# Units 0 to 3 of the first two batches ahead of turning the others, one load for identity and vectors, and past products with own tokens stationary

### What does this kernel compute?

```python
x = x + ssm(layernorm(x))
x = x + experts(layernorm(x))        # gated experts, chosen by token id
x = x + attention(layernorm(x))      # linear attention with a router

def ssm(x):                          # HID 512, 64 heads of 8, N 128, chunks of 128
    z, xBC, dt_raw = split(x @ W_in.T)
    xBC = silu(causal_conv(xBC, conv_w))          # 4 taps
    xs, Bc, Cc = split(xBC)
    dt = softplus(dt_raw + dt_bias)
    cum = cumsum(dt * -exp(A_log))
    y = sum over j <= i of (Cc[i] . Bc[j]) * exp(cum[i] - cum[j]) * dt[j] * xs[j]
    y = (y + D * xs) * silu(z)
    return rmsnorm(y) @ W_out.T
```

### Which lines change?

The identity matrix is no longer a load and tile of its own: it is the first 128 columns of `vecs`. The weights of xs tiles 1 and 2 come as one load ahead of x of batches 2 and 3, and tile 3 as another. On PE both first batches are turned together, then come units 0 and 1 of each and units 2 and 3 of the pair, and only then batches 2 and 3 are turned; units 4 and 5 move up as well. Batch 1 is normalised on DVE as the others are, and no longer by ACT with a shift. On DVE the taps of units 0 and 1 of batch 0 come ahead of the statistics of batches 2 and 3, those of batch 1 and of units 2 and 3 ahead of the own taps. The products of past with own tokens were 16 with 32 columns in two parts; they are 4 with the own tokens stationary and 224 columns, copied by ACT, turned by 2 PE transposes, and copied again. Some counts of the products of ones change. The diff, cut to its core:

```diff
-WARM_FRONT, WARM_LOAD = (6, 0), (3, 4, 3)
+WARM_FRONT, WARM_LOAD = (0, 4), (2, 2, 3)
...
@@ sync
             load(flat(x_all[:, 0, :, :], "p c d"), t["x_past"][0], in_x[0])
-            load(ident[:, :], t["ident"], in_ident)
+            load(vecs[:, :], t["vecs"], in_vecs)
             load(flat(x_all[:, 1, :, :], "p c d"), t["x_past"][1], in_x[1])
-            load(vecs[:, :], t["vecs"], in_vecs)
             load(flat(w_x[:, MB, :, :], "p k n"), t["w_b"], in_wb)
             load(flat(w_x[:, 0, :, :], "p k n"), t["w_0"], in_w0)
+            load(flat(w_x[:, 1:3, :, :], "p m k n"), t["w_1"], in_w1)
             for b in range(2, B):
                 load(flat(x_all[:, b, :, :], "p c d"), t["x_past"][b], in_x[b])
             load(flat(w_dt[:, :, :], "p k n"), t["w_dt"], in_dt)
-            load(flat(w_x[:, 1:MB, :, :], "p m k n"), t["w_1"], in_wx)
+            load(flat(w_x[:, 3, :, :], "p k n"), t["w_3"], in_wx)
...
@@ tensor
-            pe.wait_ge(in_ident, 16)
+            pe.wait_ge(in_vecs, 16)
             transpose_h(0)
+            transpose_h(1)
             keep_warm(WARM_LOAD[0], FIRST_WARM_BANK)
...
             first_channels(0, 0)
             pe.wait_ge(in_w0, 16)
             first_channels(1, 0)
-            keep_warm(WARM_LOAD[1], FIRST_WARM_BANK)
-            transpose_h(1)
             pe.wait_ge(hT_sb, 2)
             first_channels(0, 1)
             first_channels(1, 1)
+            pe.wait_ge(in_w1, 16)
+            past_channels(2)
+            past_channels(3)
             transpose_h(2)
+            keep_warm(WARM_LOAD[1], FIRST_WARM_BANK)
             transpose_h(3)
             keep_warm(WARM_LOAD[2], FIRST_WARM_BANK)
             step_sizes()
             pe.wait_ge(in_wx, 32)
             own_channels(0)
             own_channels(1)
-            past_channels(2)
+            past_channels(4)
             own_step_sizes()
-            past_channels(3)
+            past_channels(5)
             exponents()
-            past_channels(4)
...
             past_weights()
-            past_channels(5)
...
+            def past_products():
+                pe.wait_ge(xc_ready, MZ + 2)
+                pe.wait_ge(cb_own_sb, 1)
+                for b in range(B):
+                    rows = slice(b * OWN, (b + 1) * OWN)
+                    mm = pe.matmul(past_psum(rows, PAST), xc_own[:, MC, rows], xc[:, MB, b, :], start=True, stop=True)
+                mm.then_inc(cb_past_ps, 1)
...
             past_channels(7)
-            past_products(0)
             past_channels(8)
             past_by_token(4)
             level(2)
             past_channels(9)
-            past_products(1)
+            past_products()
             past_by_token(6)
+            past_products_by_token()
...
@@ scalar
             deviation(0)
+            deviation(1)
             turned(0)
-            deviation(1)
+            turned(1)
             act.wait_ge(in_vecs, 16)
             first_tap_of_first(0, 0)
-            act.wait_ge(shift_ready, 1)
-            for c in range(C):
-                ins = act.activation(x_all[:, 1, c, :], x_all[:, 1, c, :], ACT.Identity, scale=rs[:, 1, c:c + 1],
-                                     bias=shift[:, c:c + 1])
-            ins.then_inc(h_ready_act, 1)
-            deviation(2)
             first_tap_of_first(1, 0)
-            turned(1)
-            deviation(3)
-            turned(2)
             act.wait_ge(first_ps, 2 * FIRST)
             first_tap_of_first(0, 1)
             first_tap_of_first(1, 1)
+            deviation(2)
+            first_tap(2)
+            deviation(3)
+            turned(2)
             turned(3)
+            first_tap(3)
...
             own_first_tap(1)
+            first_tap(4)
...
-            first_tap(2)
             act.wait_ge(scanned, 2)
             act.activation(w_heads[:, :, 0:PAST], dta_from[:, :, 1:], ACT.Exp).then_inc(w_exp, 1)
-            first_tap(3)
+            first_tap(5)
...
-            first_tap(4)
             for group in range(2):
                 act.wait_ge(own_taps, 3 * HALO * (group + 1))
...
             act.activation(z[:, :], PS[:, 5, :], ACT.Silu).then_inc(z_sb, 1)
-            first_tap(5)
...
@@ vector
             token_stats(0)
+            token_stats(1)
             normalised(0)
-            token_stats(1)
+            normalised(1)
+            dve.wait_ge(in_vecs, 16)
+            tap_of_first(0, 0, 1)
+            tap_of_first(0, 0, 2)
+            tap_of_first(1, 0, 1)
+            tap_of_first(0, 0, 3)
+            tap_of_first(1, 0, 2)
+            tap_of_first(1, 0, 3)
             token_stats(2)
-            shifted(1)
             token_stats(3)
             normalised(2)
             normalised(3)
+            dve.wait_ge(past_taps[0], FIRST)
+            for tap in range(1, TAPS):
+                for n in range(FIRST):
+                    tap_of_first(n, 1, tap)
...
+            unit_tap(2, 1)
+            unit_conv(2)
+            unit_tap(3, 2)
+            unit_tap(3, 3)
             own_tap(0, 1)
...
-            unit_tap(2, 1)
-            unit_conv(2)
-            unit_conv(3)
+            unit_tap(4, 1)
             unit_conv(4)
```

More of the change, by code:

```diff
@@ L96, in shape_constants @@
     route[:, KD] = (k == j) - (k // QV == j // QV) / np.float32(QV)
-    return {"decay_masks": decay.reshape(P, -1), "cb_masks": cb.reshape(P, -1), "ident": np.eye(P, dtype=np.float32),
+    return {"decay_masks": decay.reshape(P, -1), "cb_masks": cb.reshape(P, -1),
             "heads": heads.reshape(P, -1), "lag_rot": lag_rot.reshape(P, -1), "route": route.reshape(P, -1)}
@@ L117, in decoder_layer @@
         w_dt, w_x, w_z = sb("w_dt", KD, H), sb("w_x", MX, KD, P), sb("w_z", KD, HID)
-        vecs = sb("vecs_sb", MX * TAPS + 2 + MZ + H)
+        vecs = sb("vecs_sb", P + MX * TAPS + 2 + MZ + H)
         w_out = sb("w_out_sb", MZ, D + 1)
-        ident, decay_m, cb_m = sb("ident_sb", P), sb("decay_m", NDECAY, OWN), sb("cb_m", NS + 1, P)
+        decay_m, cb_m = sb("decay_m", NDECAY, OWN), sb("cb_m", NS + 1, P)
         ids, experts_w = sb("ids_sb", P, dt=I32), sb("experts_w", E, KD, D)
@@ L124, in decoder_layer @@
         heads_m, lag_rot, route_m = sb("heads_m", KD + 1, P), sb("lag_rot_sb", B - 1, P), sb("route_m", KD + 1, P)
-        at = MX * TAPS
-        conv_w, dt_bias, a_log = vecs[:, 0:at].rearrange("p (m k) -> p m k", k=TAPS), vecs[:, at:at + 1], vecs[:, at + 1:at + 2]
+        at = P + MX * TAPS
+        ident, conv_w = vecs[:, 0:P], vecs[:, P:at].rearrange("p (m k) -> p m k", k=TAPS)
+        dt_bias, a_log = vecs[:, at:at + 1], vecs[:, at + 1:at + 2]
         norm_w, d_skip = vecs[:, at + 2:at + 2 + MZ], vecs[:, at + 2 + MZ:at + 2 + MZ + H]
-        st, mv, var_ln, rs, shift = sb("st", B, C, 6), sb("mv", B, C, 2), sb("var_ln", B, C), sb("rs", B, C), sb("shift", C)
+        st, mv, var_ln, rs = sb("st", B, C, 6), sb("mv", B, C, 2), sb("var_ln", B, C), sb("rs", B, C)
         mhalf, eps_col, one_col, ones = sb("mhalf", C), sb("eps_col", 1), sb("one_col", 1), sb("ones", P)
@@ L143, in decoder_layer @@
         cb_own, cbm, cb_diag, cbd, cb_past = sb("cb_own", P), sb("cbm", NS + 1, P), sb("cb_diag", P), sb("cbd", 1), \
-            sb("cb_past", B * C, OWN)
+            sb("cb_past", C, P)
+        cb_by_own = sb("cb_by_own", PAST)
         junk, coef, own_term = sb("junk", P), sb("coef", H), sb("own_term", HID)
@@ L179, in decoder_layer @@
         ones_set, hT_own_ready = sem("ones_set"), sem("hT_own_ready")
[L180 to L184, removed]
+        in_dt, in_wb, in_w0, in_w1, in_wx, in_vecs, in_decay, in_z, in_cbm, in_own, in_out, in_experts, in_route, in_heads, in_last = sems(
+            "in_dt in_wb in_w0 in_w1 in_wx in_vecs in_decay in_z in_cbm in_own in_out in_experts in_route in_heads in_last")
+        pool_const, stats, var_log1, rstd_ready, hT_ps, hT_sb = sems(
+            "pool_const stats var_log1 rstd_ready hT_ps hT_sb")
+        h_ready = sem("h_ready")
         dt_ps, u_ready, sp_act, dt_ready, dta_ready, scanned, w_exp, w_heads_ready, w_past_ps, dt_own_ps, dt_own_sb, ex_ps, \
@@ L253, in by_batch, with past_psum @@
             return ap.rearrange("p (b t) -> p b t", b=B)
-        def past_psum(c, b, n=1):
-            at = B * H + (c * B + b) * OWN
-            return PS[0:ROWS[c], 3, at:at + n * OWN]
+        def past_psum(rows, width):
+            return PS[rows, 3, B * H:B * H + width]
         def tok_psum(n, c):
@@ L314, in transpose_h @@
             def transpose_h(b):
[L316 to L319, removed]
+                pe.wait_ge(h_ready, b + 1)
                 if b >= 2:
@@ L450, in _, with past_products_by_token @@
             past_weights()
-            past_channels(5)
[L453 to L460, removed]
-                    for c in range(C):
-                        mm = pe.matmul(past_psum(c, b), xc[:, MB, b, c * P:c * P + ROWS[c]],
-                                       xc_own[:, MC, b * OWN:(b + 1) * OWN], start=True, stop=True)
+            def past_products():
```

(34 more changed lines are left out.)

### Where does the old version spend its time?

One profiled execution on the slowest core, in us unless ns is written; L12 is line 12 of the kernel. 1 busy time (PEld: TensorE's weight loads), 2 busy tenths in 40 slices (PEclk: granted clock), 3 DMA queues, 4 the chain that ended last, 5 costly groups with the idle time before them and its releaser, 6 DMA issues.

```text
span 84.6 us, 1480 instructions; the slowest of 8 cores (84.0 to 84.6 us)
## 1 busy us (share of the span) xinstructions
PE 76.2 (90%) x532; PEld 56.7 (67%) x532; DVE 51.6 (61%) x134; ACT 42.1 (50%) x114; POOL 30.7 (36%) x52
## 2 busy tenths in 40 slices
PE   5999958789999996999999999999999999989950
PEld 5999938629646452657547354577998989867820
DVE  0344466990399986599999995733648160365430
ACT  6023393719930699995337986072121032566600
POOL 2000001110660287599999999702300030040000
PEclk9999999999999999999999999999999999999999
DMA  2879979997997763000000000000000000000001
GB/s 21 208 148 294 272 197 332 243 173 197 306 240 178 162 171 111 0 0 0 0 0 0 0 0 8 0 0 0 0 0 0 0 0 12 0 0 0 0 0 62
DMA packets 4423, 7.06 MB, mean 83 GB/s; under 512 B 704, under 2 KB 2752, under 8 KB 4288
## 3 DMA queue, kind: packets, MB, share of 16 engines
q1 hardware_dynamic: 4416, 6.97, 32.0%
HBM read 6.83 MB, written 0.13 MB: 82 GB/s over the span
## 4 chain that ended last, share of the span: by engine, by line
PE 52%; ACT 17%; DVE 14%; DMA 7%; issue 4%; SPq 3%; DVEq 0%; ACTq 0%
PE PS L478 7%; DMA x_all<-in_x_past 7%; DVE xc_own L1014 5%; PE PS L387 5%; PE PS L362 4%; PE PS L569 4%; PE PS L575 4%; PE PS L494 4%; SPq L276 3%; PE PS L627 2%; PE PS L334 2%; PE PS L549 2%; PE PS L503 2%; PE PS L414 2%; ACT xc L650 2%
## 5 line engine op out<-in xcount | busy, mean ns | idle before, releaser
L1023 DVE SCALAR_TENSOR_TENSOR xc<-PS,vecs_sb,xc 128x446 f32<-128x446 f32 (+2 forms) x24 | 15.1, 671 | 2.2 <-ACT xc L650 2.1
L362 PE MATMUL PS<-ones 128*128 128x128 f32 x92 | 14.6, 313 | 1.1 <-DVE ones L973 1.1
L362 PEld LDWEIGHTS PS<-ones 128*128 128x128 f32 x92 | 13.8, 226 | 1.4 <-DVE ones L973 1.1
L387 PE MATMUL PS<-hT,w_x 128*128 128x448 f32 x32 | 13.6, 548 | 0.0
L387 PEld LDWEIGHTS PS<-hT,w_x 128*128 128x128 f32 x32 | 5.5, 190 | 3.6 <-issue 3.5
L716 ACT ACTIVATE xc<-xc 128x448 f32<-128x448 f32 x10 | 5.6, 585 | 4.4 <-DVE xc L1023 4.4
L1014 DVE SCALAR_TENSOR_TENSOR xc_own<-PS,vecs_sb,xc_own 128x128 f32<-128x128 f32 x18 | 4.7, 344 | 3.6 <-ACT xc_own L695 3.6
L875 POOL COPY hT_own<-hT 128x64 f32<-128x64 f32 x4 | 0.9, 236 | 15.4 <-ACT hT L662 15.4
L928 POOL TENSOR_TENSOR src<-xsd,ex_slot 128x512 f32<-128x512 f32 x6 | 6.2, 1070 | 0.0
L979 DVE BATCH_NORM_STATS2 st<-x_all 128x6 f32<-128x256 f32 x8 | 3.0, 417 | 5.2 <-DMA x_all<-in_x_past 5.2
L494 PEld LDWEIGHTS PS<-ident_sb,xc 128*128 128x128 f32 (+1 forms) x32 | 3.5, 135 | 3.3 <-DVE past_src L1077 1.3
(11 more groups left out here) (182 smaller groups left out, 144.1 us busy)
## 6 DMA issues: line engine op xcount, KB each, us to landing
x_all<-in_x_past SPq DMA_DIRECT2D x4, 256.0 KB, 5.3
experts_w<-in_ctxT SPq DMA_DIRECT2D x1, 1024.0 KB, 15.1
w_z<-in_w_z SPq DMA_DIRECT2D x1, 512.0 KB, 8.8
w_out_sb<-in_w_out SPq DMA_DIRECT2D x1, 512.0 KB, 11.9
cb_m<-in_cb_masks SPq DMA_DIRECT2D x1, 448.0 KB, 7.8
w_x<-in_w SPq DMA_DIRECT2D x1, 384.0 KB, 5.7
w_qk<-in_w_qk SPq DMA_DIRECT2D x1, 256.0 KB, 11.9
w_v<-in_w_v SPq DMA_DIRECT2D x1, 256.0 KB, 13.4
```

The source lines that it names most:

```text
L362: pe.matmul(PS[:, bank, 0:P], ones[:, :], ones[:, :], start=True, stop=True)
L387: mm = pe.matmul(unit_psum(n), w_x[:, m, kd, :], hT[:, kd, 2 * pair:2 * pair + 2, 0:PAST], start=(kd == 0), stop=(kd == KD - 1))
L1023: dve.scalar_tensor_tensor(mine[:, :, tap:], unit_psum(n)[:, :, 0:PAST - tap], conv_w[:, m, HALO - tap:TAPS - tap], mine[:, :, tap:], ALU. ...
```

### How fast was the old version?

| what | value |
|---|---|
| time, median of 3 runs | 86.55 us (86.21 to 86.56) |
| the profiled execution: its time | 86.45 us |
| its span | 84.6 us (cores 84.0 to 84.6) |
| busy: PE, DVE, ACT, POOL | 76.2, 51.6, 42.1, 30.7 us |
| busy in 37.00 to 48.00, of 11.00: PE, DVE, ACT, POOL | 10.88, 10.86, 6.67, 11.00 us |
| granted TensorE clock | 0.991 to 1.000 of full speed |
| chain that ended last: PE, ACT, DVE, DMA | 52%, 17%, 14%, 7% |

### What did the forecast say?

The prediction took POOL's gapless list behind z, which follows the step sizes, to set the end: 86.5 + 1.2 for the later turning - 0.5 for the removed first tap = 87.2 us, range 86.2 to 88.0.

### What happened to the run time?

Change in run time: +4.3%.

The changed kernel took 90.45 us (median; 89.55 to 90.70) against 86.42 us for the kernel before (86.21 to 86.56): ratio 1.043, 95% interval 1.035 to 1.052. It is 4.0 us slower; 87.2 us was forecast, and 88.0 was the upper end of the range. One of the four executions, the one of 90.70 us, counts as slow, because the cores of one die took longer in it at a lower clock; the mean of the other three is 90.15 us against 86.40, which makes 3.7 us. The profiled execution took 89.55 us with a span of 87.8 us.

The account below looks back on a forecast made before the run.

Parts of the forecast that it names:

- late step sizes: On ACT, step sizes, own taps and scan wait for the last batch's turning and were to come 1.2 us later.
- Where the end is set: End of the state space part: the sum in `yz` follows z through POOL's gapless list, starting 0.7 us later.
- the new products: Products of past with own tokens, own tokens stationary: to cost less than half (0.87 us for the first old group), off the path.
- The first two units: On PE, products of units 0 and 1 were to end near 13.4 us instead of 14.85, no longer awaiting the third batch.
- When the last batch is turned: Both turnings and ACT's last copy were to end near 18.3 us against 17.09, behind two units and six DVE taps.
- The 0.52 us of the first tap: On ACT, one first tap of 0.52 us between scan and z goes away, so z comes about 0.7 us later.
- What is gained lies beside this path: DVE and PE have less left after 28 us and the past products get cheaper, without bringing POOL's end forward.
- the lighter middle: DVE and PE have less left after 28 us; this was counted as gain beside the path, with no cost.

### Why was the prediction wrong?

**Main cause.** The change made the kernel 4.0 us slower (90.45 against 86.42), where 0.7 was forecast, and only the late step sizes were in the forecast. Three costs make it up. Work put ahead of turning batches 2 and 3 makes the step sizes late: about 1.1 us. The new form of the products of past with own tokens makes TensorE wait for a copy on ScalarE: 1.0 us, for with it alone the kernel before took 87.02 us against 86.03. And the moved work and that wait leave TensorE idle, and its clock falls: about 1.9 us, for with products of ones in all three idle stretches, which kept every core at 0.993 or more, the changed kernel took 88.10 against 85.98, 2.1 us over the kernel before instead of 4.0. The 1.1 us are what is left of these 2.1 without the 1.0 of the products. In the profile of the changed kernel, its fastest execution, the sum of past and own terms starts 3.3 us later on the slowest core: 1.25 on z, 1.0 from the products and 1.0 from one fall of the clock.

**Where the end is set (right only with the old products).** The prediction said that the sum of past and own terms follows z through GpSimd's gapless list, and z the step sizes. With a delay alone put ahead of the step sizes of the kernel before, the time rose by 1.85 us, and the distance from the end of z to the start of that sum stayed at 19.85 us, against 19.83 before. With the new products put into the kernel before it is 20.84 us, and GpSimd waits 0.57 us for a term that TensorE's levels bring late.

**The first two units (right).** Their products were to end near 13.4 instead of 14.85; they ended at 13.43.

**When the last batch is turned (mis-sized).** The forecast was 18.3 us, 1.2 later; it was 18.89, 1.8 later. Of the 0.6, 0.45 are two products of ones (four instructions) that stand between the two turnings and were not counted, the rest small waits. The 0.52 us of the first tap that left ScalarE's list came back as said: z came 1.25 later instead of 0.7. That moving the work was what made it late is shown by putting it back: with the units and taps behind the turning again, the old products, and batches 0 and 1 still turned together, the last batch was turned at 15.93 and the kernel took 84.95 us against 85.98, faster than before.

**"What is gained lies beside this path": the lighter middle (the step that failed).** The prediction took TensorE's lighter middle as harmless and put its cost at nothing. From 31.0 to 34.67 us TensorE was busy for 0.75 us of 3.67, 0.66 of them turnings, for it waits there for the own taps' Silu, and the next past unit is further down its list. In the profiled execution the granted clock then fell to the lower level (1.2 GHz instead of 2.4) on five of eight cores. On a core where it fell, two products of past channels took 2.76 us instead of 1.67, and the sum started 1.1 us later than on a core of the same execution with full clock. The Trainium skill, "TensorE: Matmul & The Clock Gate", section "Part 1: The HAM clock gate", says that the throttled state is the default, that activity releases it, and that the gate stands at half or at full rate; the trace agrees, with 1.00 on full cores and 0.50 in the stretch 35 to 37 on core 4. The other three executions that the median counts took 90.2 to 90.7 us, with a mean clock of 0.959 to 0.962 on their slowest core against 0.974 in the profiled one of 89.55; that they had a second fall is likely, but no trace shows it.

**"What is gained lies beside this path": the new products (failed too).** They were to cost TensorE less than half and to lie off the path. They cost 1.03 us (0.59 and 0.44) against about 1.74, a good half, and they brought a dependence of TensorE on ScalarE and back, whose copy stands behind a Silu and a first tap: TensorE waited 1.5 us. Alone in the kernel before that cost 1.0 us, and in the changed kernel with all stretches filled the distance from z to the sum was longer by the same 1.0 us on six of eight cores (0.4 on the other two). In the changed kernel as it is, one of the three cores at full clock did not show it (19.90 us); why it was spared stays open. The wait is also the second place where the clock fell: with only the stretch around the past weights filled, a level of products took 4.27 us instead of 2.58, and the old products took the time from 91.1 to 87.91 us. The Trainium skill, "TensorEngine Tiling (Array Packing)", section "Theoretical Speedup", gives up to four times for stationary operands of at most 32 columns. The trace agrees in kind: four products of 224 columns took 0.58 us with 32 stationary columns, where eight with 128 took 3.19, so 1.60 for four: 2.7 times. The product was not what cost; the way through ScalarE was.

### What carries over to other kernels?

Ask of work that is moved forward both what it now stands in front of and what it leaves behind: here it delayed the turning of the last batch by 1.8 us where it went (z by 1.25), and emptied the stretch that had kept TensorE's clock up. Before a kernel with single microseconds at stake is called done, read the granted clock of every core, and look for stretches with TensorE mostly idle: with one of three filled the clock still fell in the other two and the time was 91.1 us, with all three filled it held and the time was 88.10. Then compare the same instructions on two cores as well, for TensorE also ran slow where the recorded clock was full. A faster form of a product that needs one more copy in between is worth what the copying engine's list lets through, not what TensorE saves.

### What did the runs show of the hardware?

- The fall is not certain: two cores with the same idle stretch (0.75 us of work in 3.67) in the same execution parted, one to 0.60 over the next 4.3 us and one at 1.00.
- Its price depends on where it falls: 1.1 us where it slowed the products of a past unit; where it met a level's products (4.27 instead of 2.58 us) the sum came 1.4 us later.
- Before the two falls on one core TensorE had been busy for 1.71 of 3.00 us and for 1.08 of 3.00; other cores of the same execution were busy for 1.25 and 1.10 of 3.00 in the same places and stayed at 1.00. The kernel before, busy for 2.70 to 3.00 of the 3.67 us from 31.0 to 34.67, stayed at full clock on all cores.
- The recorded clock does not show all of it: with the first stretch left unfilled, eight instructions of ones took 2.05 us on one core and 1.13 on another at a recorded 1.00 on both, and the sum came 1.0 us later on the first.
